# Query and key parts split in PSUM, output bias as an identity product, idle products on TensorE: a macaron block with relative attention

**Trace summary.** One profiled execution on the slowest core, in us unless ns is written; L12 is line 12 of the kernel. 1 busy time (PEld: TensorE's weight loads), 2 busy tenths in 40 slices (PEclk: granted clock), 3 DMA queues, 4 the chain that ended last, 5 costly groups with the idle time before them and its releaser, 6 DMA issues.

```text
span 494.7 us, 12407 instructions
## 1 busy us (share of the span) xinstructions
PE 448.5 (91%) x4464; PEld 223.0 (45%) x4464; DVE 434.7 (88%) x1123; ACT 388.9 (79%) x731; POOL 210.5 (43%) x435
## 2 busy tenths in 40 slices
PE   1989369889999999999999999999999999999485
PEld 1344032345454454554555545545555544443252
DVE  4877865997999999999999999999999899757965
ACT  1865224568999999999999999999999778799152
POOL 6930038794635435373443635544354522210020
PEclk9979655658999999999999999999999999999958
DMA  4002899979988896988989798798979720000002
GB/s 135 1 0 81 218 295 359 359 236 362 317 267 256 252 349 222 301 284 249 280 258 341 223 301 278 236 285 262 335 231 285 228 76 5 4 2 0 0 1 85
DMA packets 82069, 102.14 MB, mean 206 GB/s; under 512 B 4884, under 2 KB 77916, under 8 KB 82008
## 3 DMA queue, kind: packets, MB, share of 16 engines
q1 hardware_dynamic: 81216, 100.86, 65.5%
q10 hardware_dynamic: 792, 0.50, 0.4%
HBM read 61.52 MB, written 39.44 MB: 204 GB/s over the span
## 4 chain that ended last, share of the span: by engine, by line
PE 78%; DVE 11%; DMA 3%; issue 3%; POOL 3%; ACT 2%; SPq 0%; DVEq 0%; ACTq 0%; POOLq 0%
PE ps L1354 24%; PE ps L1340 14%; PE ps L1331 10%; PE ps L1314 10%; PE ps L1290 6%; PE ps L1222 4%; PE ps L1231 2%; DVE far_max L1096 2%; PE ps L1371 2%; PE ps L1198 2%; DVE bias L1006 1%; DVE norms L948 1%; PE ps L1240 1%; DMA bias<-in_x 1%; DMA q<-max_row 1%
## 5 line engine op out<-in xcount | busy, mean ns | idle before, releaser
L881 ACT ACTIVATE probs<-ps 128x512 f32<-128x512 f32 x512 | 266.9, 617 | 13.3 <-PE ps L1340 11.9
L1314 PE MATMUL ps<-k,q 48*128 48x512 bf16 (+3 forms) x704 | 181.1, 336 | 1.8 <-DVE near_max L1093 1.1
L1093 DVE CUSTOM_DVE_ANT_0 score_copy<-ps,bias 128x512 bf16<-128x512 f32 x256 | 166.4, 688 | 10.3 <-PE ps L1314 7.4
L1096 DVE TENSOR_REDUCE far_max<-ps 128x1 f32<-128x512 f32 x256 | 165.6, 683 | 5.8 <-PE ps L1314 5.8
L1354 PE MATMUL ps<-probs,v_all 128*32 128x512 f32 x1024 | 137.2, 608 | 1.5 <-ACT probs L881 1.5
L1340 PE MATMUL ps<-q,k 51*128 51x512 bf16 (+3 forms) x704 | 132.1, 322 | 0.3 <-ACT qe_stage L874 0.2
L1331 PE MATMUL ps<-ident,bias 64*128 64x64 f32 x1408 | 112.1, 228 | 0.2
L1331 PEld LDWEIGHTS ps<-ident,bias 64*128 64x128 f32 x1408 | 105.6, 140 | 14.6 <-ACT probs L881 7.2
L874 ACT COPY qe_stage<-ps 128x512 f32<-128x512 f32 x128 | 74.5, 592 | 29.6 <-PE ps L1290 23.8
L1314 PEld LDWEIGHTS ps<-k,q 48*128 48x128 bf16 x704 | 55.7, 95 | 34.5 <-DVE far_max L1096 15.0
L688 POOL TENSOR_SCALAR_AFFINE_SELECT bias<-bias 128x384 f32<-128x384 f32 (+1 forms) x64 | 37.1, 580 | 64.9 <-DMA bias<-qe_dram 64.8
(11 more groups left out here) (102 smaller groups left out, 377.8 us busy)
## 6 DMA issues: line engine op xcount, KB each, us to landing
bias<-qe_dram SPq DMA_DIRECT2D x64, 768.0 KB, 7.8
qe_dram<-qe_stage SPq DMA_DIRECT2D x64, 512.0 KB, 8.9
q<-q_rows SPq DMA_DIRECT2D x32, 192.0 KB, 8.2
k<-k_rows SPq DMA_DIRECT2D x28, 102.0 KB
bias<-in_x SPq DMA_DIRECT2D x2, 512.0 KB, 5.7
out<-bias SPq DMA_DIRECT2D x4, 256.0 KB, 2.5
q_rows<-bias SPq DMA_DIRECT2D x1, 768.0 KB, 3.6
q_rows<-late_rows SPq DMA_DIRECT2D x1, 768.0 KB, 11.3
```

The costliest lines, as they stand in the source:

```text
L881: act.activation(probs[:, 4 * (n % 2) + t, :], ps[:, from_bank, :], ACT.Exp).then_inc(t_freed, 1)
L1093: dve.tensor_tensor_reduce(score_copy[:, t, :], ps[:, from_bank, :], bias[:, s, h, qt, :], 1.0, -3.0e38, ALU.add, ALU.max, near_max[:, par ...
L1096: dve.tensor_reduce(far_max[:, par, tile:tile + 1], ps[:, from_bank, :], AX_X, ALU.max).then_inc(s_freed, 1)
L1314: yield pe.matmul(out, q_set[rows, s, h, P * qt:P * qt + P], keys, start=True, stop=True)
```

**Timings so far.**

| what | value |
|---|---|
| time, median of 3 runs | 492.98 us (492.72 to 493.67) |
| the profiled execution, its own time | 496.51 us |
| its span in the profile | 494.7 us |
| TensorE products busy | 448.5 us (91%), 4464 instructions |
| VectorE busy | 434.7 us (88%) |
| ScalarE busy | 388.9 us (79%) |
| GpSimd busy | 210.5 us (43%) |
| chain that ended last, by engine | PE 78%, DVE 11%, DMA 3%, issue 3%, POOL 3%, ACT 2% |
| mean granted TensorE clock | 0.923 |

**Reference program.**

```python
# B = 2, T = 1024, D = 128, H = 16 heads of 8, G = 4 key/value groups
def attn(x, Wq, Wk, Wv, Wo, E):
    q, k, v = x @ Wq.T, x @ Wk.T, x @ Wv.T        # in heads; k and v repeated 4 times
    q = q * (1.0 / hd) ** 0.5
    scores = einsum('bhqd,bhkd->bhqk', q, k)
    dist = clip(pos[None, :] - pos[:, None], -127, 127) + 127
    scores = scores + einsum('bhqd,kqd->bhqk', q, E[dist])
    return (softmax(scores) @ v) @ Wo.T

def ffn(x, Win, bin_, W1, b1, W2, b2, Wout, bout):
    s = x @ Win + bin_                            # 64 channels
    h = relu(s[..., None] * W1 + b1)              # 16 units in each channel
    g = einsum('btmh,mh->btm', h, W2) + b2
    return g @ Wout + bout

x = x + 0.5 * ffn(layernorm(x))
x = x + attn(layernorm(x))
x = x + 0.5 * ffn(layernorm(x))
```

**Change tried.**

- The parts of queries and keys: before, ScalarE moved the projection out of PSUM in float32, and VectorE (first batch row) or ScalarE and GpSimd (second row) cut it into three parts in SBUF. After, ScalarE writes each part straight from PSUM, and between two parts TensorE adds minus the part to the same bank with a negative identity in bf16. The scale of the queries moves into the weights.
- The output bias of the feed-forward: before, GpSimd added half of it to x (`x_biased`). After, TensorE lays it into the bank with an identity product ahead of `widen`, which adds to it.
- Three places in the prologue get idle bf16 products (`spin`), 16, 24, and 6 after each of four `qe` with 24 behind them.
- The order: the first query load goes out on ScalarE's queue; the shared hidden rows of round 1 are cut at 8 and 11 instead of at 11; the rounds' norms, the far scores and the parts of the second batch row are interleaved anew; GpSimd's early list is reordered.

```diff
+ACT_GOES = (0, 8, 11, 14)
+PE_GOES = [sum(j < PE_UNITS[1] for j in ACT_ORDER[1][:n]) for n in ACT_GOES]
...
         Q_BANKS, K_BANKS, V_BANK = ((2, 3), (4, 1)), ((0, 1), (2, 4)), (2, 1)
-        FFN_S, FFN_HIDDEN = (2, 6, 6, 2), (3, 7, 5, 3)
-        FFN_OUT = ((0, 1), (4, 1), (4, 6), (0, 1))
+        FFN_S, FFN_HIDDEN = (2, 6, 6, 2), (3, 7, 5, 5)
+        FFN_OUT = ((0, 1), (4, 1), (4, 6), (7, 3))
...
+                sp.wait_ge(k_parts, 2 * i + 2)
                 store_k(0, i)
-            sp.wait_ge(q_stored, PARTS_STORED)
-            load_q(0)
-            load_q(1)
             sp.wait_ge(k_stored, PARTS_STORED)
             sp.wait_ge(pads_written, 48)
...
-            for b in range(B):
-                pool.wait_ge(x_loaded[b], 16)
-                x_biased_of(b, x_in[b])
             pool.wait_ge(rows_loaded, 16)
-            for dst, a, b in ((wq, at_q, at_k), (wk, at_k, at_v)):
-                pool.tensor_copy(dst.rearrange("p (d h) -> p d h", d=HD), w_row[:, a:b].rearrange("p (h d) -> p d h", d=HD)
-                                 ).then_inc(w_sorted_ready, 1)
+            pool.tensor_scalar(wq.rearrange("p (d h) -> p d h", d=HD), w_row[:, at_q:at_k].rearrange("p (h d) -> p d h", d=HD),
+                               (1.0 / HD) ** 0.5, None, ALU.mult).then_inc(w_sorted_ready, 1)
+            pool.tensor_copy(wk.rearrange("p (d h) -> p d h", d=HD), w_row[:, at_k:at_v].rearrange("p (h d) -> p d h", d=HD)
+                             ).then_inc(w_sorted_ready, 1)
             rstd_of(2)
...
@@ -732,28 +703,25 @@
             clear_rest(0, 1)
             rstd_of(3)
             for quarter in range(4):
+                keep_last(0, quarter)
+
+            pool.wait_ge(g_ready, 2)
+            pool.wait_ge(v_in_psum, 1)
+            for half in range(2):
+                clear_rest(1, half)
+            for quarter in range(4):
                 fix(0, quarter)
             for quarter in range(4):
                 keep_last(1, quarter)
-            pool.wait_ge(g_ready, 2)
-            pool.wait_ge(v_in_psum, 1)
-            pool.wait_ge(k_split_step, 4)
-            for half in range(2):
-                clear_rest(1, half)
-            rests_of_parts()
-            for quarter in range(2):
-                fix(1, quarter)
             for quarter in range(4):
                 keep_last(2, quarter)
             max_rests(0)
-            for quarter in range(2, 4):
+            for quarter in range(4):
                 fix(1, quarter)
             keep_last(3, 0)
-            last_parts()
             pool.wait_ge(x_new, 4)
             clear_rest(2, 0)
-            pool.wait_ge(q_rest_by_pool, 2)
-            pool.wait_ge(k_rest_by_pool, 2)
+            pool.wait_ge(v_in_psum, 2)
             clear_rest(2, 1)
             for quarter in range(2):
...
             rstd_of(5)
-
-            pool.wait_ge(xn_ready, 6 * QT)
-            x_biased_of(1, x1[:, QT:2 * QT, :])
 
         @block.scalar
...
-            def scale_q(b):
-                for c in range(2):
+            def part_of_q(b, i, c):
+
+                if i == 0:
                     act.wait_ge(q_in_psum, 2 * b + c + 1)
-                    act.mul(q32[b][:, c * BANK:(c + 1) * BANK], ps[:, Q_BANKS[b][c], :], (1.0 / HD) ** 0.5
-                            ).then_inc(q_scaled, 1)
-
-            def shift_k(b):
-                for c in range(2):
+                else:
+                    act.wait_ge(q_rests, 4 * b + 2 * (i - 1) + c + 1)
+                act.copy(q_split[b][:, i, c * BANK:(c + 1) * BANK], ps[:, Q_BANKS[b][c], :]).then_inc(q_parts, 1)
+
+            def part_of_k(b, i, c):
+
+                if i == 0:
                     act.wait_ge(k_in_psum, 2 * b + c + 1)
-                    act.activation(k32[b][:, c * BANK:(c + 1) * BANK], ps[0:2 * G * HD, K_BANKS[b][c], :], ACT.Identity,
-                                   bias=kshift[:, 0:1]).then_inc(k_shifted, 1)
-
-            def cut(i):
-
-                for parts, value, rest, done, rest_made in ((q_split, q32, q_rest, q_cut_by_act, q_rest_by_pool),
-                                                            (k_split, k32, k_rest, k_cut_by_act, k_rest_by_pool)):
-                    if i:
-                        act.wait_ge(rest_made, i)
-                    else:
-                        act.wait_ge(*((q_scaled, 4) if parts is q_split else (k_shifted, 4)))
-                    act.copy(parts[1][:, i, :], (value, rest)[i][1]).then_inc(done, 1)
+                else:
+                    act.wait_ge(k_rests, 4 * b + 2 * (i - 1) + c + 1)
+                act.activation(k_split[b][:, i, c * BANK:(c + 1) * BANK], ps[0:2 * G * HD, K_BANKS[b][c], :], ACT.Identity,
+                               bias=kshift[:, 0:1]).then_inc(k_parts, 1)
 
             act.dma_start(w_row[:], w_rows).then_inc(rows_loaded, 16)
...
             s_copy(1)
-            relus(1, ACT_ORDER[1][:ACT_FIRST])
+            def relus_of_go(i):
+                relus(1, ACT_ORDER[1][ACT_GOES[i]:ACT_GOES[i + 1]])
+
+            relus_of_go(0)
             xn_t_copy(2)
+            for i in range(3):
+                part_of_q(0, i, 0)
+                part_of_q(0, i, 1)
+            relus_of_go(1)
             act.wait_ge(e_loaded, 48)
-            scale_q(0)
-            shift_k(0)
-            relus(1, ACT_ORDER[1][ACT_FIRST:])
+            part_of_k(0, 0, 0)
+            part_of_k(0, 0, 1)
+            load_q(act, 0)
+            for i in (1, 2):
+                part_of_k(0, i, 0)
+                part_of_k(0, i, 1)
+            relus_of_go(2)
 
             def stage_qe(j):
...
-            for j in range(8, Q_FIRST):
-                stage_qe(j)
-            scale_q(1)
-            shift_k(1)
-            cut(0)
+
+            part_of_q(1, 0, 0)
+            part_of_q(1, 0, 1)
+            stage_qe(8)
+            part_of_q(1, 1, 0)
+            stage_qe(9)
+            part_of_q(1, 1, 1)
+            stage_qe(10)
+            part_of_q(1, 2, 0)
+            stage_qe(11)
+            part_of_q(1, 2, 1)
+            part_of_k(1, 0, 0)
+            stage_qe(12)
+            part_of_k(1, 0, 1)
+            stage_qe(13)
+            part_of_k(1, 1, 0)
+            stage_qe(14)
+            part_of_k(1, 1, 1)
+            stage_qe(15)
+            part_of_k(1, 2, 0)
+            part_of_k(1, 2, 1)
             for n in range(-S_LEAD, SLOTS + 2):
                 slot(n)
...
 
-            def residual(r, dst):
-
-                b = r % B
-                dve.wait_ge(x_biased_ready, r + 1)
+            def residual(r, src, dst):
                 for c in range(2):
                     dve.wait_ge(y_in_psum, 2 * r + c + 1)
                     dve.scalar_tensor_tensor(out=flat(dst[:, 4 * c:4 * c + 4, :]), in0=ps[:, FFN_OUT[r][c], :], scalar=0.5,
-                                             in1=flat(x_biased[b][:, 4 * c:4 * c + 4, :]),
+                                             in1=flat(src[:, 4 * c:4 * c + 4, :]),
                                              op0=ALU.mult, op1=ALU.add).then_inc(x_new, 1)
-
-            def split(parts, value, rest, step):
-
-                dve.tensor_copy(parts[0][:, 0, :], value[0]).then_inc(step, 1)
-                dve.wait_ge(step, 1)
-                dve.tensor_tensor(rest[0], value[0], parts[0][:, 0, :], ALU.subtract).then_inc(step, 1)
-                dve.wait_ge(step, 2)
-                dve.tensor_copy(parts[0][:, 1, :], rest[0]).then_inc(step, 1)
-                dve.wait_ge(step, 3)
-                dve.tensor_tensor(parts[0][:, 2, :], rest[0], parts[0][:, 1, :], ALU.subtract).then_inc(step, 1)
 
             def place_v(b):
...
                                          op0=ALU.mult, op1=ALU.add).then_inc(e_ready, 1)
-            dve.wait_ge(q_scaled, 2)
-            split(q_split, q32, q_rest, q_split_step)
-            dve.wait_ge(k_shifted, 2)
-            dve.wait_ge(v_in_psum, 1)
...
 
-            residual(1, x1_of[1])
-            moments(3, x1_of[1])
-            for sc, t in FAR[:FAR_FIRST]:
-                score_max(sc, t)
-            normalised(3, x1_of[1])
+            residual(1, x_in[1], x1_of[1])
+            layer_norm(3, x1_of[1])
             xn_t_copy(3)
...
 
+            def out_bias(r):
+
+                pe.wait_ge(bout_loaded, 16)
+                for bank in FFN_OUT[r]:
+                    pe.matmul(ps[:, bank, :].rearrange("p (t d) -> p t d", d=D), ident[:],
+                              bout[:].rearrange("p (o d) -> p o d", o=1).broadcast_to([P, 4, D]),
+                              start=True, stop=False, skip_group_check=True)
+
             def widen(r):
-
                 b = r % B
                 pe.wait_ge(g_ready, r + 1)
                 for t in range(QT):
                     rows = slice(M * (t // 4), M * (t // 4) + M)
                     last = pe.matmul(ps[:, FFN_OUT[r][t // 4], P * (t % 4):P * (t % 4) + P],
-                                     g_t[b][rows, P * (t % 4):P * (t % 4) + P], wout[rows, :], start=True, stop=True)
```

(172 more changed lines are left out.)

28 lines of the change are left out of this document (5 added, 23 removed).

**After the run.** Run time went up by 1.1%.

| | before | changed |
|---|---|---|
| median of 4 executions | 493.33 us (492.72 to 495.09) | 500.44 us (496.96 to 502.62) |
| ratio, with its 95% interval | | 1.0113 (1.0068 to 1.0157) |
| profiled execution, its own time | 496.51 us | 496.96 us |
| span, mean granted clock | 494.7 us, 0.923 | 495.2 us, 0.960 |

The change made the kernel slower, by 1.1% by the ratio and by 7.1 us by the medians. A second measurement of the changed kernel, ten executions beside nineteen of before on one chip, gave 504.22 us (496.9 to 510.63) against 494.13 us (491.2 to 497.71). So the changed kernel is slower and also spreads wider, 14 us in place of 6.5. Medians here are over all executions, while the ratios leave out those that lie more than 1.5% above the fastest of their kernel.

A forecast was written before the change was run, and what follows sets the result against it. The start of slot 0, after a prologue of some 108 us, plus the tail was taken to set the time. Overlapping prologue terms of about 14 us counted as 8: 492.98 - 8 - 1.5 = 483.5 us, within 475.5 to 489.5.

The forecast's parts named there:

- The step by which 4.20 us of GpSimd's work on the remainders of the parts, and the wait ahead of it, go from the way to slot 0: GpSimd in the prologue: the 4.20 us of remainders at 89.77 us go, with the wait for the second row's projections.
- First round, 2 to 3 us from GpSimd's bias addition: First feed-forward round: a VectorE sum takes 2.74 us beside GpSimd's bias addition, neighbours 0.76; removing the addition saves 2 to 3.
- Two products out of the way of the transposes, about 1 us: TensorE in the prologue: of fourteen products (8.15 us, 0.58 each) ahead of the norm's transposes, two leave, saving about 1 us.
- The query load 1 to 2 us earlier: Prologue, first VectorE split to query load: 8.9 us becomes about 7 with ScalarE copies, products and a store, saving 1 to 2.
- The second round and its norm some 5 us earlier: Prologue: VectorE loses the splits, so the second feed-forward round, its norm and transposes come some 5 us earlier.
- Idle products lift the clock: Prologue: idle products should lift the 0.50 clock from 54 us, less surely at 102 to 106 us; no separate size given.
- The tail, 1.5 us: Tail, clock 0.50 at 472 us after an idle gap: four bias products fall into that gap, perhaps 1.5 us come back.
- The way to the other side that I named: Prologue: ScalarE waits for the query store amid key parts, idle products delay real ones; slot 0 3 us later, 496 us; slower 0.06.

**Why the prediction was wrong.**

The prediction was 483.5 us (475.5 to 489.5) at 0.90 for faster; the changed kernel took 500.44 us against 493.33. Its frame held: between the first and the last exponents it is 349 to 352 us in every trace, so the time is set by when slot 0 starts, plus the tail. It forecast slot 0 about 8 us earlier. The two profiled executions have it 3.0 us later (110.65 against 107.68).

**The main cause is that the new prologue puts more on the way to slot 0, the first slot of the attention pipeline, than it takes off, in two places.**

- **GpSimd's order, 3.5 us.** The step by which 4.20 us of GpSimd's work on the remainders of the parts, and the wait ahead of it, go from the way to slot 0 failed. They went, but the same edit moved the first two fixes of unit 1's bias behind the maxima of unit 0. VectorE's list has a near maximum of unit 1 ahead of the copy of those maxima, so it waited 3.58 us. With this order alone put into the kernel before, that took 498.12 against 494.64 us (ratio 1.0067, 1.0032 to 1.0101). The reordered lists stood in the diff, and I read only what left them.
- **The second row's split products and copies, a term put at nothing.** I counted no time for them, only what VectorE and GpSimd were rid of. The changed kernel with only the bias addition back on GpSimd, idle products and all orders kept, took 505.55 against 494.74 us (ratio 1.0206, 1.0132 to 1.0280), while the kernel before with the bias product alone was as fast as before, 494.56 us. With GpSimd's order put back the changed kernel still took 506.29 us. When the second row's eight split products were then left out (so that its three parts are copies of the whole value) it took 497.06, and when, instead of being left out, they and the projections stood behind the early far scores, 497.44. These two ran on another chip than the 506.29, with before at 494.64 and 494.13 us. In traces at full clock up to 80 us, the stretch from the first far to the first near maximum took 15.5 us with the eight products and 12.5 without, and slot 0 began at 107.5 and 105.5 us.

  The rest of the difference is in long executions: with the products six of ten were between 506.3 and 512.4 us, at mean clocks of 0.925 to 0.936; without them none was above 500 us, at 0.946 to 0.963. In the one trace of the changed prologue above 508 us, the stretch was at half clock, TensorE was its chain from 74.6 to 90.7 us, it took 23.1 us, and VectorE starved for 12.5 us. Before, mostly at half clock, it was 18.9 us with 5.4 us of such waits. At full clock the changed stretch was 15.8 us, and part of its chain, 74.9 to 79.7 us, was ScalarE's copies of the parts and for `qe`. So at half clock the new stretch is 4.2 us longer than that of before; at full clock it is 3.1 us shorter than the same, and no trace has the stretch of before at full clock.

**What stays open.** Leaving out and moving the products gave nearly the same median, so the runs do not tell added work from order. The one trace of the moved products, at half clock, still has 22.5 us. That it is rare in that kernel (2 of 11 executions above 504 us) is measured; why, is not. That the products raise the median rests on the long executions and on two sets of ten from two chips: by their ratios the changed kernel with GpSimd's order put back (1.0058, 1.0003 to 1.0113) and the same without the eight products (1.0038, 1.0006 to 1.0069) cannot be told apart. Long executions are not a matter of the chip alone, since 503.1 to 508.2 us, with the bias addition back on GpSimd, was measured on the chip of the 497.06.

The other steps, in turn:

- *First round, 2 to 3 us from GpSimd's bias addition: 0.7 us at most.* Three sums on VectorE fell from 4.45 to 2.47 us when GpSimd's additions were gone. But VectorE then waited 2.56 us for TensorE's ten products of the same sum, so its residual began 1.4 us sooner. With the bias product alone even that was lost: the transposes stood behind seven hidden-sum products of the next round, the query projection began at 39.63 us against 39.69, and the first query product came at 55.27 against 55.26. In the changed kernel, with two of those products moved behind them, it began at 38.3 us, and at 39.0 where GpSimd's additions were put back. By the Trainium skill, "SBUF — State Buffer", section "Who interferes with whom", a VectorE operation with both inputs in SBUF contends with GpSimd's reads. The trace agrees: the three sums, with two such inputs, took 4.45 us beside the additions and 2.47 without. Whether the operation bounds is read from the chain alone.
- *Two products out of the way of the transposes, about 1 us: it came, from a misread row.* The fourteen of 8.15 us were records, two for each float32 product, so seven products, and the two that left take 2.0 us at full clock and 2.3 at half. With the bias addition back on GpSimd the transposes began at 36.0 us, against 37.6 in the kernel before at the same full clock, and behind 16 idle products of 0.9 us the query projection at 39.0, against 39.7.
- *The query load 1 to 2 us earlier: the load yes, its use no.* It was issued at 47.1 us instead of 50.6, but the first product came at 57.1 us instead of 55.3. The step looked at the load and not at TensorE's list in front of the product. The chain of waits of the changed kernel:

```profile
47.13 0.45 ACTq L466
47.58 2.85 ACT bias L803 x5
50.43 0.71 ACT qe_stage L786
51.28 2.81 PE ps L1184 x6
54.09 1.72 PE ps L1191 x4
55.81 1.34 PE ps L1262 x24
57.15 0.38 PE ps L1291 x4
```

  ScalarE's copies of the key parts (2.85) stand ahead of the hidden rows that TensorE's next sums need. Three hidden sums (2.81), the bias products (1.72) and 24 idle products (1.34) then fill the 6 us before the product.
- *The second round and its norm some 5 us earlier: missed for the same reason.* The first far maximum came at 68.3 us, against 68.6 in the profile before and 65.8 where the clock had been high.
- *Idle products lift the clock: held to 80 us, and no further.* It was then at 0.50 up to 114 us, and the value projection's products, which before had run at full clock (1.08 us for eight records), took 1.92. VectorE waited for them, and from the first near maximum to the row maxima it took 13.2 instead of 10.7 us. Without idle products the clock was already at 0.55 on the mean from 50 to 56 us and at 0.50 from 66 to 70, and the kernel was no faster, 509.64 against 504.22 us.
- *The tail, 1.5 us: not shown.* After the last exponents it is 36.8 us before and 35.2 after, but 38.7 with the bias product alone and 38.2 in a kernel without it. It was 34.6 us in a trace that kept the clock at 1.00 from 460 to 490 us, and 38.2 in one with 0.50 from 470 to 480, so these traces differ by more than the term.

I also took the profile before as typical. It was of an execution 3.2 us above the median, with the clock at half speed for those seven products of 8.15 us. At full clock the kernel before reaches its first query product at 55.26 and not 58.06 us, so 2.8 us that I meant to win were not there. The way to the other side that I named had slot 0 right in the two traces (3 us later), but the time, 496 us, lies 4.4 below the measured median, and its first cause was not there: ScalarE had no wait for the query store, only 0.45 us of issuing the load. That idle products delay real ones was there in part, 1.34 us ahead of the first query product.

**What to carry to other kernels.**

When a change reorders an engine's list, read for every moved item who waits for it and what stands behind that waiter. Two fixes moved behind one maximum cost 3.5 us of the 4.20 us that the removed work was to give. Work moved to TensorE should be priced at half clock too, with the copies on another engine that alternate with it: the same stretch took 15.8 us at full clock and 23.1 at half. Before trusting the rows of one profile, compare its execution with the median: here 3.2 us lay between them, as much as the terms of the sum.

**What the runs showed of the hardware.**

Executions of the changed kernel differed by 14 us with no change in their work, and more than those of the kernels beside it: 491.2 to 497.7 us before (491.7 to 500.8 on another chip), 496.9 to 510.6 changed, 494.3 to 499.9 with GpSimd's order put back and without the eight products. In the traces the clock was granted at 1.00 (2.4 GHz) or 0.50 (1.2 GHz), and at other places in each execution. In one trace of the changed kernel it was 1.00 from 50 to 56 us, in the other 0.72 on the mean, and slot 0 came 2.8 us later. The Trainium skill, "TensorE: Matmul & The Clock Gate", section "Part 1: The HAM clock gate", states for the start of a kernel that the number of slow products varies between runs of the same kernel. Here the traces show the same program at another clock 50 us in.

The mean clock of every execution goes with its time. In the changed kernel it was 0.957 to 0.960 near 497 us, 0.938 to 0.941 near 506 and 0.927 to 0.935 above 508 us. With the two levels 1.00 and 0.50 that is, as an estimate from these means and spans, some 40 us at half clock in the first and some 70 in the last. Where those of the long executions lay was not traced in this kernel. More time at half clock does not by itself make a kernel slower than another: the kernel before took 493 us at a mean of 0.934, and the changed one 497 us at 0.960.

A busy TensorE did not keep its clock. From 76 to 80 us it was busy 3.64 of 4.00 us, and the clock was granted at 0.50 from 80 us:

```profile
76.00:80.00 4.00, 3.64 (x15) 1.13 (x15) 2.35 (x4) 4.00 (x9) 3.85 (x9) 0.99 0.88 310
80.00:84.00 4.00, 3.55 (x12) 0.86 (x11) 2.76 (x5) 2.36 (x5) 1.61 (x6) 0.50 0.83 268
84.00:88.00 4.00, 4.00 (x18) 3.38 (x18) 2.65 (x9) 0.00 (x0) 0.00 (x0) 0.50 1.00 228
```
